# Second attention of a two-layer kernel: transposed outputs, division on Pool, router weights behind the output projection

## The chip, the cores and the metric

The kernel runs on one core of a Trainium2 chip. The metric is the device time of one execution in microseconds (us). A core has five engines that run side by side and wait for each other through semaphores: TensorE (PE in the profile; its weight loads are shown as PEld), VectorE (DVE), ScalarE (ACT), GpSimd (POOL) and SyncE (SP), which here only issues DMA transfers. An engine takes its instructions in order, so an instruction that waits holds up everything behind it on that engine.

## What is computed

The reference runs two layers on `x` of shape (4, 2048, 256): a linear attention, a quantised feed-forward network (FFN), a softmax attention, and a mixture of experts, each followed by a residual sum and a layer norm. The change touches the softmax attention (16 heads of 16 elements) and the router behind it:

```python
scores = jnp.einsum('bhqd,bhkd->bhqk', q, k) / np.float32(np.sqrt(HD))
attn = jax.nn.softmax(scores, axis=-1)
out = jnp.einsum('bhqk,bhkd->bhqd', attn, v)
out = out.transpose(0, 2, 1, 3).reshape(b, s, NH * HD)
return out @ wo.T
...
x = _layernorm(x + _L1_attn_ref(x, ...), axis=-1)
...
router_logits = jnp.einsum('gth,he->gte', x.astype(jnp.float32), w_router.astype(jnp.float32))
```

## The kernel before

`make_plan` writes one list of steps by hand. Every engine's program walks through that list and does its part of each step, so the list sets the order on every engine and on SP's queue. Steps are named by short strings: `S`, `M`, `c2`, `fo` and so on; each engine has a function of that name if it has a part in the step.

The second attention works on 16 groups `n` (a batch of 2048 tokens and four heads), each in four blocks `qc` of 512 queries, each block in 16 steps of 128 keys. The order inside a step is `ORDER = "SSMMSSVB"`: `S` is a score product whose exponential ScalarE takes into `Pb`; `M` is a score product for a later block, of which VectorE takes only the row maxima (`MR`); `V` is the weighted sum with the values, gathered over 16 steps in PSUM bank 3; `B` is a slot for one background unit, used in every second step (in every step of the last group). `M` has two double banks of PSUM in turn, and a third `M` waits for VectorE to have read the first. At the start of group `n` SP issues the load of group `n + 1` (`fetch_group`: nine transfers into `QS`, `KS` and `VA`); that load waits until the last `V` of group `n - 1` has left the buffers. The loads for the maxima (`fm`, into `QM` and `KM`) come four times a group, one head each.

The values have a column of ones, so a block's output in bank 3 has, for each of four heads, 16 rows of output and in row 16 the sums of the exponentials, with the queries along the free dimension. When the 16th `V` of a block is done, ScalarE copies bank 3 into `Ob` (`c1`). In the step after, `c2` multiplies `Ob` by a selection matrix `sel` on TensorE, which turns it round to queries on partitions and brings the sums alongside; VectorE takes reciprocals (`den`) and writes the quotients into `at2`. The next copy into `Ob` waits for that product.

Background units are of two kinds. `prep_order` makes a batch's queries, keys and values (transposes `pt`, products `pa`, `pp`, `pv`; batch 0 beside the FFN, batches 1 to 3 inside the attention). `finish_order` follows a batch's last group (in the last batch each quarter): for each tile of 128 tokens a transpose of `at2` (`ft`), the output projection and the residual sum into `eb` (`fo`); for four tiles the layer norm (`st2`, `ap2`); then for each tile a transpose of the normed `eb` (`fr`) and the router product into the logits `L` (`fg`). That is 19 units for a quarter, 76 for a batch. In `phase1`, between the first attention and the FFN, weights are folded by small products.

Of the kernel before, what the change touches and what calls it, by code (L numbers as in the profile page):

```python
# [16 lines left out]
P = 128  # L17
NT = 64
D = 256
# [8 lines left out]
LEAD = 10  # L28
KRATE = 40
# [47 lines left out]
def prep_order(b):  # L77

    for c in range(4):
        for k in range(2):  # L80
            yield [("pt", b, c, k)]
        yield ([("pl", *divmod(4 * b + c + 1, 4))] if b and 4 * b + c + 1 < 16 else []) + [("pa", b, c)]
        for w in "qk":
            for ht in range(2):
                yield [("pp", b, c, w, ht)]
            yield [("ps", b, c, w)]
        for j in range(4):
            yield [("pv", b, c, j)]
    yield [("prepared", b)]


def finish_order(b, quarters):
    for q4 in quarters:
        T0 = 16 * b + 4 * q4
        for j in range(4):
            yield ([("fl", T0)] if j == 0 else []) + [("ft", T0 + j)]
            yield [("fo", T0 + j)]
# [3 lines left out]
        for j in range(4):  # L101
            yield [("fr", T0 + j)]
            yield [("fg", T0 + j)]
# [62 lines left out]
def make_plan():  # L166
# [4 lines left out]
    def background():  # L171
        while bg:
# [6 lines left out]
            ready.update(u for u in units if u[0] == "fg")  # L179
# [92 lines left out]
    def output(n, qc):  # L272
        plan.append(("c2", n, qc))
# [12 lines left out]
    for step in range(1025):  # L286
# [12 lines left out]
        for part in ORDER:  # L299
# [8 lines left out]
            elif part == "V" and step:  # L308
# [4 lines left out]
                elif x % 16 == 0 and step > 1:  # L313
                    output(*divmod((step - 2) // 16, 4))
            elif part == "B":
                if st % 2 or n == 15:
                    background()
                if n > 11 and st % 2 == 0 and ("fg", 31) in ready:
                    plan.extend(next(moe, []))
    output(15, 3)  # L320
# [32 lines left out]
A_STAGES = ("S", "R1", "pt", "pa", "pp", "pv", "ft", "fr")  # L353

D_STAGES = ("M", "c2", "fo", "fg", "r6", "r8")


def program(nc, t, ctx):
# [112 lines left out]
    wo1 = take("wo1", [P, 2, 256])  # L471
    wr8 = take("wr8", [P, 2, 8])
    sel = take("sel", [P, 68])
# [6 lines left out]
    pres = take("pres", [P, 2, 512])  # L480
    stack_at = top[0]
# [12 lines left out]
    at2 = [take(f"at2{i}", [P, 16, 256]) for i in range(2)]  # L494
# [3 lines left out]
    aT2 = take("aT2", [P, 2, P])  # L498
    rT2 = take("rT2", [P, 2, P])
    den = take("den", [P, 16])  # L500
# [36 lines left out]
    for e, o in enumerate((0, 8192, 24576, 4096, 12288, 16384, 20480, 28672)):  # L537
# [10 lines left out]
    vdr = dram("vdr", (4, 16, 4, P, P))  # L548

# [16 lines left out]
     pool_ps, pool_R2) = (sem(n) for n in (  # L566
        "pool_setup", "pool_res", "pool_k2", "pool_phi", "pool_q", "pool_pq", "pool_eps",
        "pool_eps1", "pool_rstd", "pool_shift", "pool_wq", "pool_qx", "pool_ps", "pool_R2"))
    (ld_ident, ld_k, ld_v, ld_n, ld_orf, ld_q, ld_o, ld_selq, ld_w, ld_l1, ld_l2, ld_xc, ld_eb, ld_route, ld_rows) = (
        sem(n) for n in ("ld_ident", "ld_k", "ld_v", "ld_n", "ld_orf", "ld_q", "ld_o", "ld_selq", "ld_w", "ld_l1",  # L570
                         "ld_l2", "ld_xc", "ld_eb", "ld_route", "ld_rows"))
    st_clear, st_x1, st_x2, st_parts = (sem(n) for n in ("st_clear", "st_x1", "st_x2", "st_parts"))
# [11 lines left out]
    beside_ffn = lambda step: step[0] in ("pt", "pa", "pp", "pv") and step[1] == 0  # L584
# [32 lines left out]
    def tensor_program(eng):  # L617
# [167 lines left out]
        def phase1():  # L785
# [3 lines left out]
            w.wait_ge(ld_l1, 48)  # L789
# [71 lines left out]
        def pt(b, c, k):  # L861
# [3 lines left out]
            else:  # L865
                w.wait_ge(act_norm, c + 1)
                w.wait_ge(act_fold, 2)
# [6 lines left out]
        def pa(b, c):  # L874
            w.wait_ge(act_A, a_of("pt", b, c, 1))
            w.wait_ge(ld_l2, 80)
# [52 lines left out]
        def c2(n, qc):  # L929
            w.wait_ge(act_Ob, at["c1", n, qc])  # L930
            w.wait_ge(ld_l2, 80)
            o = for_dve("c2", n, qc)
            for i in range(4):
                d = mm(o[:, 68 * i:68 * i + 68], Ob[:, i * P:(i + 1) * P], sel)
            d.then_inc(pe_D, 1)

        def ft(T):
            b, q4 = T // 16, T // 4 % 4
            w.wait_ge(dve_D, d_of("c2", 4 * b + 3, q4 if b == 3 else 3))
            o = for_act("ft", T)  # L940
            for k in range(2):
                d = tr(o[:, k * P:(k + 1) * P], at2[b % 2][:, T % 16, k * P:(k + 1) * P])
            d.then_inc(pe_A, 1)

        def fo(T):
            w.wait_ge(act_A, a_of("ft", T))
            o = for_dve("fo", T)
            mm(o[:, 0:256], aT2[:, 0, :], wo1[:, 0, :], True, False)
            mm(o[:, 0:256], aT2[:, 1, :], wo1[:, 1, :], False, True).then_inc(pe_D, 1)

        def fr(T):
            w.wait_ge(dve_norm, norm_at["ap2", T // 4 * 4])
            o = for_act("fr", T)
            for k in range(2):
                d = tr(o[:, k * P:(k + 1) * P], eb[:, T % 4, k * P:(k + 1) * P])
            d.then_inc(pe_A, 1)

        def fg(T):
            w.wait_ge(act_A, a_of("fr", T))
            o = for_dve("fg", T)  # L960
            mm(o[:, 0:8], rT2[:, 0, :], wr8[:, 0, :], True, False)
            mm(o[:, 0:8], rT2[:, 1, :], wr8[:, 1, :], False, True).then_inc(pe_D, 1)
# [39 lines left out]
        def ed(g, e):  # L1002
# [5 lines left out]
            for s in range(2):  # L1008
                for f in range(8):
# [4 lines left out]
                  "o": o, "phase1": phase1, "tt": tt, "up": up, "dn": dn, "phase2": phase2, "pt": pt, "pa": pa,  # L1014
                  "pp": pp, "pv": pv, "M": M_, "R1": R1, "S": S, "V": V, "c2": c2, "ft": ft, "fo": fo, "fr": fr, "fg": fg,
# [5 lines left out]
    def scalar_program(eng):  # L1021
# [83 lines left out]
        def phase1():  # L1105
# [5 lines left out]
            copy(wkR[0:64, :], bank(6)[0:64, 0:256]).then_inc(act_fold, 1)  # L1111

# [53 lines left out]

        def pp(b, c, qk, ht):
# [864 lines left out]
```

## Time and profile before

| What | Value |
|---|---|
| median of three runs | 5342.49 us (5341.65 to 5348.25) |
| profiled execution, whole time | 5341.11 us |
| its span, first to last instruction | 5339.3 us |
| PE busy in the span | 4647.7 us (87%) |
| DVE busy | 3598.9 us (67%) |
| ACT busy | 2809.5 us (53%) |
| POOL busy | 1101.1 us (21%) |
| score maxima on DVE (L1434) | 2048 of 1219 ns |
| exponentials on ACT (L1188) | 4096 of 597 ns |
| product with `sel` on PE | 512 instructions of 275 ns (median) |

The busy times are shares of one profiled execution. An engine's share is a mean over stages that have different limits, so it is read stage by stage. In rows of the timeline, the first number is the start in us from the beginning of the span, the second the time from the first to the last instruction of the row, and a number in brackets is how long the engine stood idle before it and what ended that. A row `SPq` is SP issuing a transfer: its duration is the time of the issue, not of the data.

### The profile page before, as it was taken

To read this page: it belongs to the slowest core of one execution; us is meant where nothing else is said; L and a number is where in the kernel's file an instruction comes from. 1 tells how busy PE (TensorE), PEld (TensorE's weight loads), DVE (VectorE), ACT (ScalarE), POOL (GpSimd) and SP (SyncE) were. 2 spreads that over 40 slices of the span, in tenths; PEclk is the share of its full clock that TensorE was granted. 3 is DMA by queue.
4 is the path that set the end of the run, shared out by engine and by line. 5 is a ranking of instruction groups with operands and counts; after the bars stand their busy time and mean duration, and the time that the engine had idled before them with its cause. 6 is when DMAs were issued, how large, how long until landed. Compare 5 with 4: busy or idle time off the path is not lost. (4 is left out here: it accounts for less than half of the span.)

```text
span 5339.3 us, 66756 instructions
## 1 busy us (share of the span) xinstructions
PE 4647.7 (87%) x25977; PEld 1764.2 (33%) x25980; DVE 3598.9 (67%) x4247; ACT 2809.5 (53%) x5360; POOL 1101.1 (21%) x1031
## 2 busy tenths in 40 slices
PE   4878887999979999999999999999989999896560
PEld 2434443656642222222222222222222222224440
DVE  2344445877877778887778887778868778741034
ACT  1222222333326778877677777677766667671010
POOL 4333223354421110002100001100000010100536
PEclk7899998999989999999999999999999999997785
DMA  3010000011212311112221112221121112103267
GB/s 109 21 52 21 24 16 8 12 56 63 75 52 92 109 70 60 37 64 101 84 78 55 53 64 99 80 79 53 57 64 48 52 46 71 45 21 128 75 105 131
DMA packets 225584, 337.75 MB, mean 63 GB/s; under 512 B 22386, under 2 KB 175744, under 8 KB 223220
## 3 DMA queue, kind: packets, MB, share of 16 engines
q1 hardware_dynamic: 212980, 314.02, 17.5%
q0 software_dynamic: 12288, 19.47, 3.0%
q8 instruction: 204, 3.34, 0.3%
q14 instruction: 112, 0.92, 0.1%
HBM read 232.70 MB, written 114.30 MB: 65 GB/s over the span
## 5 line engine op out<-in xcount | busy, mean ns | idle before, releaser
L1434 DVE TENSOR_REDUCE mx<-ps 128x1 f32<-128x1024 f32 x2048 | 2407.8, 1219 | 538.8 <-PE ps L621 497.3
L1188 ACT ACTIVATE Pb<-ps 128x512 f32<-128x512 f32 x4096 | 2193.4, 597 | 571.1 <-PE ps L621 538.5
L621 PE MATMUL ps<-QS,KS 98*128 98x512 bf16 x4096 | 1264.9, 388 | 58.3 <-ACT Pb L1188 36.1
L621 PE MATMUL ps<-Pb,VA 128*32 128x512 f32 x8192 | 1108.5, 614 | 0.1
L621 PE MATMUL ps<-KM,QM 64*128 64x512 bf16 x4096 | 671.2, 393 | 81.8 <-DVE mx L1434 69.6
L621 PEld LDWEIGHTS ps<-QS,KS 98*128 98x128 bf16 x4096 | 283.9, 99 | 1027.5 <-ACT Pb L1188 789.6
L1693 POOL CAST mrow<-mres 16x128 bf16<-16x128 f32 x64 | 18.3, 286 | 1940.8 <-ACT mres L1025 1940.8
L621 PEld LDWEIGHTS ps<-KM,QM 64*128 64x128 bf16 x4096 | 170.6, 93 | 629.7 <-issue 296.4
L621 PEld LDWEIGHTS ps<-Pb,VA 128*32 128x32 f32 x8192 | 162.0, 108 | 393.7 <-issue 392.7
L621 PE MATMUL ps<-wdT,hT 128*128 128x256 f32 (+1 forms) x768 | 196.1, 398 | 18.4 <-DVE X L1419 16.4
L1317 DVE TENSOR_TENSOR phi<-ps,ns 128x1024 f32<-128x1024 f32 x64 | 78.2, 1222 | 190.2 <-PE ps L621 190.1
L1570 DVE SCALAR_TENSOR_TENSOR XF<-yb,gk,XF 128x256 f32<-128x256 f32 x128 | 62.0, 484 | 194.1 <-DMA yb<-eo,sloti 139.9
L1643 POOL TENSOR_SCALAR vpe<-mv 128x4 f32<-128x4 f32 x64 | 15.1, 235 | 793.7 <-DVE mv L1275 793.2
L621 PE MATMUL ps<-wgT,xqT 128*128 128x352 f32 x512 | 173.0, 483 | 0.0
L621 PE MATMUL ps<-wo_e,h 128*80 128x256 f32 x512 | 126.9, 410 | 48.5 <-ACT h L1233 28.3
L621 PEld LDWEIGHTS ps<-wdT,hT 128*128 128x128 f32 (+1 forms) x768 | 141.7, 193 | 74.1 <-issue 48.6
L1042 ACT ACTIVATE phi<-phi 128x1024 f32<-128x1024 f32 x64 | 67.6, 1057 | 186.8 <-DVE phi L1317 186.8
L621 PE MATMUL ps<-wuT,xqT 128*128 128x352 f32 x512 | 162.3, 460 | 0.0
L1726 POOL DMA_INDIRECT yb<-eo,sloti x128 | 136.5, 1067 | 114.8 <-issue 94.3
L1707 POOL DMA_INDIRECT xin<-XF,sloti x128 | 125.9, 983 | 143.4 <-DMA XF<-x2d 103.1
L1350 DVE RECIPROCAL rB<-ps 128x512 f32<-128x512 f32 x28 | 94.0, 3357 | 86.8 <-PE ps L621 86.8
L1682 POOL CAST parts<-pres 128x1024 bf16<-128x1024 f32 x32 | 37.4, 1168 | 496.3 <-ACT pres L1025 490.6
(220 smaller groups left out, 4823.9 us busy)
## 6 DMA issues: line engine op xcount, KB each, us to landing
QM<-qd SPq DMA_DIRECT2D x128, 256.0 KB
KM<-kd SPq DMA_DIRECT2D x128, 256.0 KB
qd<-parts SPq DMA_DIRECT2D x96, 256.0 KB, 2.6
kd<-parts SPq DMA_DIRECT2D x96, 256.0 KB, 2.9
QS<-qd SPq DMA_DIRECT2D x64, 384.0 KB
KS<-kd SPq DMA_DIRECT2D x64, 384.0 KB
vdr<-vst SPq DMA_DIRECT2D x64, 256.0 KB, 2.8
XF<-x2d SPq DMA_DIRECT2D x32, 512.0 KB
```

The costliest lines, as they stand in the source:

```text
L621: return eng.matmul(out, a, b, start=start, stop=stop, skip_group_check=skip)
L1042: eng.activation(phi[n % 3], phi[n % 3], ACT.Exp, bias=0.0, scale=1.0).then_inc(act_phi, 1)
L1188: eng.activation(Pb[(u - 1) % 9], o, ACT.Exp, bias=0.0, scale=0.25).then_inc(act_A, 1)
L1317: eng.tensor_tensor(phi[n % 3].rearrange("p (a b) -> p a b", a=16), bank(1, 2).rearrange("p (a b) -> p a b", a=16), wide(ns[C % 2][:, j, : ...
L1350: eng.reciprocal(f["rB"], bank(b7)).then_inc(dve_rec, 1)
L1434: eng.tensor_reduce(mx4[qc % 2][:, 4 * i + q, h:h + 1], o, AX, ALU.max).then_inc(dve_D, 1)
L1570: eng.scalar_tensor_tensor(out=XF[i][:, j, :], in0=yb[y], scalar=gk[:, k, T0 + j:T0 + j + 1], in1=XF[i][:, j, :], op0=ALU.mult, op1=ALU.ad ...
L1643: eng.tensor_scalar(vpe[:, i, :], mv[:, i, :, 1], EPS_LN, None, ALU.add).then_inc(pool_eps, 1)
L1682: eng.tensor_copy(parts[:, 0, :, :], pres).then_inc(pool_ps, 1)
L1693: eng.tensor_copy(mrow[0:16, 0, :], mres[0:16, :]).then_inc(pool_R2, 1)
L1707: eng.indirect_dma_start(out=xin[g][:, :], out_offset=bass.IndirectOffsetOnAxis(ap=sloti[:, k, T:T + 1], axis=0), in_=XF[i][:, j, :], in_o ...
L1726: eng.indirect_dma_start(out=yb[y], out_offset=None, in_=eo[g][:, :], in_offset=bass.IndirectOffsetOnAxis(ap=sloti[:, k, T:T + 1], axis=0) ...
```

## The change

The output of a block is no longer turned round. `c2`, `sel` and `at2` go. Instead, in steps of their own after the copy into `Ob`, spread over the block: SP loads the four rows of sums from `Ob` into `pk` (128 x 16, `oa`), VectorE takes reciprocals in place (`ob`), SP writes them to DRAM (`rd`, `oc`) and reads them back to all partitions of their head (`den`, `od`), Pool multiplies `Ob` by `den` (`oe`), and SP stores the rows into `aTb`, where the features lie on partitions as the output projection wants them (`og`). So `ft` goes too. The output projection has eight more columns, `wo` times the router weights less their mean, so that `fo` also gives a part of the logits; the other part comes from `px`, a product of the attention's transposed input with the same centred router weights, in the preparation. VectorE adds the two, and `ap2` scales the logits by the reciprocal deviation. `fr` and `fg` go. `phase1` gets the products that fold the weights.

```diff
+OUT = {0: "oa", 2: "ob", 3: "oc", 5: "od", 7: "oe", 9: "og"}
...
 def prep_order(b):
...
+        yield [("px", b, c)]
...
 def finish_order(b, quarters):
...
-            yield ([("fl", T0)] if j == 0 else []) + [("ft", T0 + j)]
-            yield [("fo", T0 + j)]
+            yield ([("fl", T0)] if j == 0 else []) + [("fo", T0 + j)]
         yield [("st2", T0)]
         yield []
         yield [("ap2", T0)]
-        for j in range(4):
-            yield [("fr", T0 + j)]
-            yield [("fg", T0 + j)]
...
 def make_plan():
...
-                elif x % 16 == 0 and step > 1:
-                    output(*divmod((step - 2) // 16, 4))
+                elif x % 16 in OUT and step > 16:
+                    output(OUT[x % 16], *divmod((step - 2) // 16 - (x % 16 > 0), 4))
...
     def tensor_program(eng):
...
         def phase1():
...
+            w.wait_ge(ld_l2, 64)
+            w.wait_ge(dve_vst, 3)
+            for k in range(2):
+                d = mm(bank(7)[:, 0:8], lat[:, 0:P], wr8[:, k, :], k == 0, k == 1)
+            d.then_inc(pe_fold, 1)
+            w.wait_ge(dve_vst, 4)
+            w.wait_ge(act_fold, 2)
+            for o in range(2):
+                for k in range(2):
+                    d = mm(bank(6)[:, 8 * o:8 * o + 8], wo1d[:, k, o * P:(o + 1) * P], wrc[:, k, :], k == 0, k == 1)
...
+        def px(b, c):
+            w.wait_ge(act_A, a_of("pt", b, c, 1))
+            w.wait_ge(dve_vst, 4)
+            o = for_act("px", b, c)
+            for j in range(4):
+                for k in range(2):
+                    d = mm(o[:, 8 * j:8 * j + 8], x2T[:, k, j * P:(j + 1) * P], wrc[:, k, :], k == 0, k == 1)
+            d.then_inc(pe_A, 1)
+        def fo(T):
+            b, q4 = T // 16, T // 4 % 4
+            w.wait_ge(ld_at, 64 * at["og", 4 * b + 3, q4])
+            w.wait_ge(act_fold, 3)
+            o = for_dve("fo", T)
             for k in range(2):
+                d = mm(o[:, 0:264], aTb[b % 2][:, k, T % 16 * P:(T % 16 + 1) * P], wo1[:, k, :], k == 0, k == 1)
...
     def scalar_program(eng):
...
         def c1(n, qc):
...
-            if x > 1:
-                w.wait_ge(pe_D, d_of("c2", *divmod(x - 2, 4)))
+            w.wait_ge(ld_at, 64 * (x - 1))
             copy(Ob, bank(3)).then_inc(act_Ob, 1)
...
     def vector_program(eng):
...
         def phase1():
...
+            eng.memset(lat[:, 0:P], 1.0 / D).then_inc(dve_vst, 1)
+            w.wait_ge(pe_fold, 3)
+            eng.tensor_tensor(wrc, wr8, bank(7)[:, 0:8].unsqueeze(1).to_broadcast([P, 2, 8]), ALU.subtract).then_inc(dve_vst, 1)
...
+        def ob(n, qc):
+            x = at["ob", n, qc]
+            w.wait_ge(ld_pk, 64 * x)
+            eng.reciprocal(pk, pk).then_inc(dve_den, 1)
...
     def pool_program(eng):
...
+        def oe(n, qc):
+            w.wait_ge(act_Ob, at["c1", n, qc])
+            w.wait_ge(ld_den, 16 * at["oe", n, qc])
+            eng.tensor_tensor(Ob, Ob, den, ALU.mult).then_inc(pool_at, 1)
...
     def sync_program(eng):
...
+        def oa(n, qc):
+            x = at["oa", n, qc]
+            w.wait_ge(act_Ob, x)
+            w.wait_ge(st_rd, 16 * (x - 1))
+            for i in range(4):
+                load(pk[32 * i:32 * i + 32, :], Ob[32 * i + 16:32 * i + 17, :]).then_inc(ld_pk, 16)
+        def oc(n, qc):
+            x = at["oc", n, qc]
+            w.wait_ge(dve_den, x)
+            w.wait_ge(ld_den, 16 * (x - 1))
+            load(rd.rearrange("h (a b) -> (h a) b", b=16), pk).then_inc(st_rd, 16)
+        def od(n, qc):
+            x = at["od", n, qc]
+            w.wait_ge(st_rd, 16 * x)
+            w.wait_ge(pool_at, x - 1)
+            load(den, rd.unsqueeze(1).to_broadcast([4, 32, 512])).then_inc(ld_den, 16)
+        def og(n, qc):
+            b, g = divmod(n, 4)
+            x, r = at["og", n, qc], 64 * (g % 2)
+            w.wait_ge(pool_at, x)
+            if b > 1:
+                w.wait_ge(pe_D, d_of("fo", 16 * (b - 2) + 15))
+            for i in range(4):
+                load(aTb[b % 2][r + 16 * i:r + 16 * i + 16, g // 2, 512 * qc:512 * qc + 512], Ob[32 * i:32 * i + 16, :]).then_inc(ld_at, 16)
```

## Rows read from the trace of the kernel before

**Rows 1.** windows view, attention stage: busy us (instructions) by engine, clock, DMA share, rate
```profile
1640.00:4815.00 3175.00, 3039.64 (x17825) 804.98 (x17825) 2489.05 (x2696) 2305.03 (x4441) 296.43 (x379) 0.98 0.20 65
```

**Rows 2.** timeline, first steps of a block: start, duration, engine, line, names
```profile
2069.00 0.60 ACT L1025 ACTIVATE Ob<-ps 128x512 f32<-128x512 f32 x1 [0.16 <-PE ps L621]
...
2070.48 1.07 PE L621 MATMUL ps<-Pb,VA 128*32 128x512 f32 x8
...
2071.48 1.11 PE L621 MATMUL ps<-sel,Ob 128*128 128x68 f32 x8
...
2074.45 1.06 PE L621 MATMUL ps<-Pb,VA 128*32 128x512 f32 x8
...
2076.42 2.36 DVE L1434 TENSOR_REDUCE mx<-ps 128x1 f32<-128x1024 f32 x2 [0.62 <-PE ps L621]
...
2077.06 1.06 PE L621 MATMUL ps<-Pb,VA 128*32 128x512 f32 x8
```

**Rows 3.** windows view, instructions on `Ob` alone: eight, nine and three blocks
```profile
2026.20:2374.50 348.30, 8.87 (x64) 7.74 (x64) 4.78 (x8) 1.00 0.15 49
...
2740.70:3169.10 428.40, 9.97 (x72) 8.71 (x72) 5.38 (x9) 1.00 0.15 49
...
4659.90:4809.60 149.70, 3.39 (x25) 2.97 (x25) 1.79 (x3) 1.00 0.06 19
```

**Rows 4.** timeline, router product of one tile
```profile
3979.17 0.61 PE L621 MATMUL ps<-wr,rT 128*128 128x8 f32 x4
```

**Rows 5.** timeline at a group's end: `Ob` copy, group load, what follows
```profile
3970.10 0.60 ACT L1025 ACTIVATE Ob<-ps 128x512 f32<-128x512 f32 x1 [0.16 <-PE ps L621]
...
3970.14 0.75 SPq L1863 DMA_DIRECT2D QS<-qd  x1
...
3978.53 1.94 SPq L1865 DMA_DIRECT2D VA<-vdr  x1
...
3980.51 16.01 SPq L1883 DMA_DIRECT2D tri<-in_tri  x1
...
3983.87 1.07 PE L621 MATMUL ps<-Pb,VA 128*32 128x512 f32 x8
...
3997.52 0.43 SPq L1886 DMA_DIRECT2D iot<-in_iot  x1
...
4001.75 0.29 DVE L1486 CAST trib<-tri 128x256 bf16<-128x256 f32 x1 [18.80 <-DMA iot<-in_iot]
...
4005.87 1.93 PE L621 MATMUL ps<-Pb,VA 128*32 128x512 f32 x8
```

**Rows 6.** timeline of SP's queue: another group load and the next transfer
```profile
2025.50 0.75 SPq L1863 DMA_DIRECT2D QS<-qd  x1
...
2047.86 8.04 SPq L1853 DMA_DIRECT2D QS<-mrow  x8
```

**Rows 7.** windows view, DMA during a group load and during head loads
```profile
2042.00:2051.00 9.00, 9.00 (x58) 1.93 (x51) 8.09 (x8) 7.04 (x15) 0.99 (x3) 1.00 0.42 147
...
2099.00:2139.00 40.00, 39.75 (x245) 9.50 (x241) 35.39 (x36) 32.10 (x61) 0.99 (x3) 1.00 0.26 100
```

**Rows 8.** windows view, granted clock after the wait of rows 5
```profile
4003.00:4008.00 5.00, 4.25 (x15) 0.67 (x16) 4.41 (x7) 1.09 (x2) 0.00 (x0) 0.50 0.00 0
```

**Rows 9.** a small load by itself, issue to landing (`sel`)
```profile
DMA to landing us min/median/max: 2.6/2.6/2.6
```

**Rows 10.** timeline of SP, second head load of a set
```profile
2105.75 1.04 SPq L1845 DMA_DIRECT2D QM<-qd  x2
```

**Rows 11.** timeline, start of the FFN: first quantiser step, last weight product
```profile
882.92 1.16 DVE L1257 TENSOR_REDUCE fs<-X 128x64 f32<-128x1024 f32 x1
...
888.40 1.11 PE L621 MATMUL ps<-eb 128*64 128x128 f32 x4 [0.77 <-ACT wqR L1025]
```

**Rows 12.** timeline after the attention: last `Ob` copy, last logits copy
```profile
4808.89 0.60 ACT L1025 ACTIVATE Ob<-ps 128x512 f32<-128x512 f32 x1 [1.19 <-PE ps L621]
...
4846.92 0.17 DVE L1472 COPY L<-ps 128x8 f32<-128x8 f32 x1 [1.91 <-PE ps L621]
```

More of the change, by code:

```diff
@@ L178, in background @@
             prepared.update(u[1] for u in units if u[0] == "prepared")
-            ready.update(u for u in units if u[0] == "fg")
+            ready.update(u for u in units if u[0] == "ap2")
             return
@@ L269, in make_plan, with output @@
     plan.append(("phase2",))
-    def output(n, qc):
-        plan.append(("c2", n, qc))
+    def output(part, n, qc):
+        plan.append((part, n, qc))
+        if part != "og":
+            return
         if n == 15:
@@ L317, in make_plan @@
                     background()
-                if n > 11 and st % 2 == 0 and ("fg", 31) in ready:
+                if n > 11 and st % 2 == 0 and ("ap2", 28) in ready:
                     plan.extend(next(moe, []))
-    output(15, 3)
+    for part in OUT.values():
+        output(part, 15, 3)
     while bg:
@@ L470, in program @@
     wvb = wkR
-    wo1 = take("wo1", [P, 2, 256])
+    wo1 = take("wo1", [P, 2, 264])
+    wrc = take("wrc", [P, 2, 8])
+    pk = take("pk", [P, 16])
     wr8 = take("wr8", [P, 2, 8])
-    sel = take("sel", [P, 68])
     eb = take("eb", [P, 4, 256])
@@ L493, in program @@
     Pb = [take(f"Pb{i}", [P, 512]) for i in range(8)] + [Pb9]
-    at2 = [take(f"at2{i}", [P, 16, 256]) for i in range(2)]
+    aTb = [take(f"aTb{i}", [P, 2, 2048]) for i in range(2)]
     low3 = top[0]
@@ L583, in program @@
     d_of = lambda *step: d_no[step]
-    beside_ffn = lambda step: step[0] in ("pt", "pa", "pp", "pv") and step[1] == 0
+    beside_ffn = lambda step: step[0] in ("pt", "pa", "px", "pp", "pv") and step[1] == 0
     a_bank = lambda step: bank(6 if beside_ffn(step) else (a_no[step] - 1) % 3)
@@ L927, in V @@
             d.then_inc(pe_V, 1)
[L929 to L934, printed above, removed]
-            d.then_inc(pe_D, 1)
[L937 to L962, printed above, removed]
+        def fo(T):
+            b, q4 = T // 16, T // 4 % 4
+            w.wait_ge(ld_at, 64 * at["og", 4 * b + 3, q4])
+            w.wait_ge(act_fold, 3)
+            o = for_dve("fo", T)
+            for k in range(2):
+                d = mm(o[:, 0:264], aTb[b % 2][:, k, T % 16 * P:(T % 16 + 1) * P], wo1[:, k, :], k == 0, k == 1)
+            d.then_inc(pe_D, 1)
         def r6(g):
@@ L1111, in phase1 @@
             copy(wkR[0:64, :], bank(6)[0:64, 0:256]).then_inc(act_fold, 1)
+            w.wait_ge(pe_fold, 4)
+            copy(wo1[:, :, 256:264], bank(6)[:, 0:16].rearrange("p (a b) -> p a b", a=2)).then_inc(act_fold, 1)
         def tt(T):
@@ L2000, in layout @@
     a["rot"] = f(r.transpose(1, 0, 2).reshape(P, 256))
-    s = np.zeros((P, 68), np.float32)
-    for h in range(4):
-        for i in range(16):
-            s[32 * h + i, 16 * h + i] = 1.0
-        s[32 * h + 16, 64 + h] = 1.0
-    a["sel"] = s
     tri = np.zeros((P, 256), np.float32)
```

84 lines of the change are left out of this document (35 added, 49 removed).

## The prediction

> **What bounds the kernel now.** I read the page first (its slices by engine show which stage is long), then the windows of the long stage, then the timeline of single steps, and last the timeline of SP's queue, because the change puts new waits there. The stage from about 1640 to 4815 us is the second attention, and TensorE is busy in 3039.64 of its 3175 us, at a granted clock of 0.98; VectorE has 2489.05 and ScalarE 2305.03 [rows 1]. So work taken off TensorE here comes off the time. But the margin is thin. An ordinary step, from one weighted sum (V) to the next, takes 2077.06 - 2074.45 = 2.61 us, and in it VectorE has two score maxima that take 2.36 us [rows 2]. TensorE has room for only two of these maxima tiles ahead of VectorE, so whenever VectorE waits for something else, TensorE stops about one step later. The chain of work that ended last tells little here: it runs through the combination of the experts' outputs at the very end, which the change does not touch.
>
> **The sum that is removed.** (1) The product with `sel`, with its division on VectorE. The step with it takes 2074.45 - 2070.48 = 3.97 us, an ordinary one 2.61 [rows 2]: 1.36 us a block, of which 1.11 is the product itself and the rest VectorE's division that the next maxima wait for. 63 blocks lie inside the attention: 86 us. The reciprocal that stays on VectorE is the same size as before (128x16) and fits into the 0.25 us a step that VectorE has over; if that cover is gone it costs at most that much a block, 16 us.
> (2) The finish of a batch. Nine blocks with finish units take 428.4 us, or 47.60 each, eight bare blocks 348.3, or 43.54 each [rows 3]. At eight background units a block that is 4.06 / 8 = 0.51 us a unit, 39 us for the 76 units of a batch. The change leaves 28 units (16 output products, 4 x 3 others). At the mean price these cost 14 us; they are the heavier ones, so the upper end is twice that, 28. I take 19, a gain of 20 a batch, 58 us over the first three batches (bounds 33 to 75).
> (3) In the last group 16 steps have 16 background slots, and a quarter's finish falls from 19 units to 7. Its three blocks take 149.7 us, 49.9 each [rows 3]. Nine fewer units that fit a block, at 0.51, give 4.6 a block: 14 us.
> (4) Behind the last block. From the copy of its output (4808.89) to the last logits (4846.92) pass 38 us [rows 12], because two quarters' finish is left over. After the change one is left, but behind a chain of four transfers; a small one takes 2.6 us to land [rows 9], so 10.4, plus some 10 issues and the Pool product, then four output products and the normalisation: about 28. I take a gain of 10 (bounds a loss of 10, a gain of 20).
>
> **What is added on TensorE.** A router product for one tile takes 0.61 us [rows 4]; `px` does four at once, so up to 2.4, taken as 2 because neighbours overlap. Twelve `px` lie in the attention (24 us), four beside the FFN, where TensorE is also the busy engine (8 us; bounds 0 to 10). At the start of the FFN VectorE now waits in `phase1` for a product that comes behind the one at 888.40 to 889.51, ahead of the quantiser that began at 882.92 [rows 11]. That moves the quantiser by about 7 us; other work already held its successor for part of that, so 4 is taken (bounds 0 to 8).
> So without waits the change is worth 86 + 58 + 14 + 10 - 24 - 8 - 4 = 132 us, and the kernel would take 5341 - 132 = 5209.
>
> **The waits that are added.** Per block there are now four hops in series: SP issues four loads into `pk` (in the step of V number 0), VectorE waits for them and takes the reciprocal (V number 2), SP stores it (3), SP waits for that and loads it back over all partitions (5), Pool multiplies (7), SP stores the result into `aTb` (9). The next copy into `Ob` is 16 steps away, 42 us, so the later hops have room. The first has not. Behind `ob` on VectorE stand all the maxima of the following steps, and TensorE waits for those at once.
> When does VectorE come to `ob`? It follows the pair of maxima at 2076.42, which ends 2078.78; the block's copy into `Ob` began at 2069.00 [rows 2]. So 9.8 us after the copy begins. In most blocks `pk` lands in time: four issues of about 0.6 us and a landing of 2.6 [rows 6, 9] make some 5 us.
> **Not at the end of a group.** There SP's queue holds the load of a later group's queries, keys and values (nine transfers, 4 MB) in the same step and ahead of `oa`, as its buffers come free with the same V; at 3970.10 and 3970.14 one sees copy and first transfer begin together, and the ninth issue ends at 3980.47 [rows 5]. SP's very next transfer, a small one, needed 16.01 us to be issued: until 3996.52, 26.4 us after the copy began [rows 5]. At another group load, begun at 2025.50, the first of eight tiny transfers was held too: 8.04 us for eight that take about 0.6 each, so the first went out near 2051, again 26 after [rows 6]. So the four `pk` loads will go out between +26.4 and +28, and land at +29 to +31.6; in rows 5 the last of three loads issued up to 3997.95 released VectorE at 4001.75, +31.6. I take +30. VectorE, there at +9.8, waits 20.2 us.
> **The price of such a wait** stands in the same rows: there VectorE waited 18.80 us for a table, and from V at 3983.87 to V at 4005.87 passed 22.0 us instead of 2.61, so 19.4 lost [rows 5]. In the 5 us after it TensorE's granted clock was 0.50, that is 1.2 GHz, after it had stood idle [rows 8]; that is taken as 2 us more. So 20.2 + 2 = 22 us a wait. It recurs at the end of each of the groups 0 to 13 (14 of the 16 group loads are issued there). At one of them the wait of rows 5 is paid already; it merges with the new one but starts earlier, in the first step, since its logits are ready earlier: about 10 more. 13 x 22 + 10 = 296.
> **Beside the head loads.** The loads for the maxima, 1 MB a head, run at 100 GB/s [rows 7], 10.5 us each; the second of a set was issued at 2105.75 [rows 10], 7 us before that block's copy (2069.00 + 43.54). It ends about 4 to 7 us behind the copy, `pk` lands 2 later, against 9.8: a wait of 0 to 3 in 15 blocks. I take 1 each, 15 us.
> The sum: 5209 + 296 + 15 = 5520 against the profiled execution's 5341.1 (span 5339.3); the median shown, 5342.49, is 1.4 higher, so 5521.
>
> **Where the Trainium skill bears on this.** While the group load ran alone, the DMA engines' share was 0.42 and head loads had 0.26 [rows 7]: neither used all sixteen. The Trainium skill (DMA: Bandwidth & Descriptors, Why a DMA increments its semaphore by 16 and not by 1) says that a DMA from SP runs on the lowest-numbered engines, as many as divide its slowest dimensions; by that `pk`'s loads share engines with the group load, and the trace agrees. The same page (Queues, rings and completion order) says that completion is not FIFO per issuing engine. Taken by itself that speaks against the wait, and the first rival is what it would do here.
>
> **Rivals.** (a) The `pk` loads are not held by the group load. Then SP issues them at +10.4 to +12.8 and they land near +15; VectorE waits about 5 us, of which TensorE covers two or three: 14 x 3 = 42. 5209 + 42 + 15 = 5266, faster than before. For it: the load leaves more than half of the DMA engines idle [rows 7]. Against it: both transfers that followed such a load in SP's queue were held for 26 us [rows 5, 6]. It decides at a landing of +20: a wait of 10.4 there, two of it covered, times 14 eats the 117 us that are left of the gain.
> (b) The wait is there but half hidden, TensorE making up for it in steps that follow. At 10 a wait, 13 x 10 + 5, it gives 5209 + 135 + 15 = 5359. Against it: 0.25 us a step over on VectorE [rows 2], and rows 5, where nothing was made up.
> (c) The chain is late in other blocks also: the store behind a head load, Pool and SP late, so that ScalarE's next copy into `Ob` waits for `aTb`. If the 15 blocks with head loads lose 10 us each instead of 1: 5520 + 135 = 5655. Against it: 42 us of room, and the chain of such a block worked out to about 33.
>
> **How the numbers follow.** Chances: the forecast 0.78, (a) 0.12, (b) 0.04, (c) 0.06. The forecast's own range: a wait priced at 17 (19 long, a step made up) with the gains at 160 gives 5341 - 160 + 13 x 17 + 8 + 15 = 5425; priced at 25 with the gains at 105 and the head loads at 45 it gives 5341 - 105 + 325 + 12 + 45 = 5618. So 5425 to 5618 is the forecast's own range. With (a) left out at 0.12, the range reaches down to 5400 for the upper part of (b) and up to 5630 for the lower part of (c), and holds the time with about 0.81. Measured differences under 0.2% can't be told from none. Faster is (a), 0.12; within 0.2% a piece of (b), 0.02; slower 0.86.
>
> **What would show it.** VectorE should show 14 long waits, before `ob`'s reciprocal, for DMA `pk`, 18 to 22 us each, and TensorE as many gaps behind maxima; the page's TensorE digits should fall in every fourth block, with granted clock below full. The step with V number 0 should be as short as the others. `px` should take about 2 us. The forecast is wrong if `pk` lands within 10 us of its copy at the group ends, if waits before the reciprocal are spread over all blocks, or if the last stage is longer by more than 20 us.

## The result and the profile after

The kernel after takes 5624.01 us (median of 8 runs, 5619.31 to 5638.1) where the kernel before takes 5346.04 (8 runs, 5340.97 to 5348.25): a ratio of 1.0528, 95% interval 1.0516 to 1.0539. It is slower by 278 us; 179 were forecast. The profiled execution of after took 5627.74 us, with a span of 5625.9.

The attention stage of after, in the windows view (columns as in [rows 1]):

```profile
1640.00:5100.00 3460.00, 2984.03 (x17051) 716.85 (x17049) 2441.13 (x2460) 2283.15 (x4338) 375.00 (x442) 0.93 0.21 67
```

Against [rows 1] TensorE has 56 us less work and VectorE 48 less, and yet the stage is longer by some 280 us and the granted clock has fallen from 0.98 to 0.93. The work went, and waits came. VectorE's waits of the stage, in the waits view (line, what it waited for: us in total, times, longest):

```profile
DVE mx L1430 <- PE ps L623: 473.9, 802, 8.0
DVE pk L1445 <- DMA pk<-Ob: 278.3, 22, 23.9
DVE eb L1451 <- DMA eb<-x1d: 132.5, 12, 28.7
...
DVE trib L1477 <- DMA iot<-in_iot: 31.1, 1, 31.1
```

The second line is the wait that was forecast. The third was not forecast. The fourth is the wait of [rows 5] for `iot` (18.80 us there), which starts earlier here, as forecast. The end of a group, in the timeline (as in [rows 5]), taken from ScalarE, SP, VectorE and TensorE:

```profile
2044.58 0.60 ACT L1024 ACTIVATE Ob<-ps 128x512 f32<-128x512 f32 x1 [0.16 <-PE ps L623]
...
2044.62 0.80 SPq L1859 DMA_DIRECT2D QS<-qd  x1
...
2053.04 2.81 SPq L1861 DMA_DIRECT2D VA<-vdr  x1
2055.89 17.20 SPq L1869 DMA_DIRECT2D pk<-Ob  x4
...
2050.65 2.36 DVE L1430 TENSOR_REDUCE mx<-ps 128x1 f32<-128x1024 f32 x2 [0.27 <-PE ps L623]
2075.50 0.25 DVE L1445 RECIPROCAL pk<-pk 128x16 f32<-128x16 f32 x1 [22.50 <-DMA pk<-Ob]
...
2054.92 0.60 PE L623 MATMUL ps<-QS,KS 98*128 98x512 bf16 x2
2076.89 0.61 PE L623 MATMUL ps<-KM,QM 64*128 64x512 bf16 x2 [21.37 <-DVE mx L1430]
```

Copy and group load begin together; SP has the ninth transfer out at 2055.85 and then needs until 2073.1 for four small ones, 28.5 us behind the copy. VectorE comes to the reciprocal at +8.4 and leaves it at +31; in the 11 group ends where no other wait comes first it leaves it at +29.8 to +32.3, after 19.1 to 23.9 us of waiting. TensorE stands from about 2055.5. During the wait, after it, and when the block runs again (windows view):

```profile
2054.00:2075.00 21.00, 1.52 (x10) 0.19 (x10) 0.00 (x0) 1.98 (x4) 0.00 (x0) 0.63 0.52 151
2076.00:2082.00 6.00, 4.59 (x16) 0.67 (x16) 4.22 (x4) 1.08 (x2) 0.00 (x0) 0.50 0.14 45
2084.00:2114.00 30.00, 30.00 (x186) 6.54 (x179) 26.82 (x25) 25.16 (x48) 0.98 (x3) 1.00 0.03 6
```

TensorE, VectorE and ScalarE do next to nothing for 21 us, and in the next 6 us the granted clock is 0.50, that is 1.2 GHz; then it is full again.

**Where the time went, block by block.** A block is here the time from one copy into `Ob` to the next; 63 of them are numbered from 0, and a group ends in the blocks 3, 7, ... 55 (14 of them). Read from the timelines of both kernels: up to the first copy +2.0 us; the 14 group-end blocks +285.3 together; the other 49 blocks -4.8; behind the last copy +4.1. That is the 286.6 by which the span grew. A bare block (with no background unit in it) went from 43.55 to 42.20 us.

The new wait for `eb` lies in two of the group-end blocks (23 and 39) and in six others. The one of block 23, from SP and VectorE:

```profile
2904.97 17.10 SPq L1869 DMA_DIRECT2D pk<-Ob  x4
2922.11 0.59 SPq L1897 DMA_DIRECT2D eb<-x1d  x1
...
2926.18 0.42 DVE L1451 TENSOR_TENSOR eb<-ps,eb 128x256 f32<-128x256 f32 x1 [28.07 <-DMA eb<-x1d]
...
2933.99 0.24 DVE L1445 RECIPROCAL pk<-pk 128x16 f32<-128x16 f32 x1
```

In this block the load of `eb` stands behind the held `pk` loads. VectorE comes to `eb` first, which takes the wait; the reciprocal behind it has none any more. Block 24, the next one, has no group end, and yet VectorE waits 14.12 us there:

```profile
3014.04 1.22 SPq L1841 DMA_DIRECT2D KM<-kd  x2
3015.30 0.61 SPq L1901 DMA_DIRECT2D x2d<-eb  x1
3027.81 0.37 SPq L1897 DMA_DIRECT2D eb<-x1d  x1
...
3031.65 0.42 DVE L1451 TENSOR_TENSOR eb<-ps,eb 128x256 f32<-128x256 f32 x1 [14.12 <-DMA eb<-x1d]
```

Here SP is not held by a load. `eb` is one buffer, and its next load may go out only when the last quarter's store from it (`x2d`) has landed. SP's own waits (waits view, 3012 to 3029) say so:

```profile
SPq L1897 <- DMA x2d<-eb: 11.9, 1, 11.9
```

In the kernel before, the eight units of `fr` and `fg` lay between that store and the next load, and the load went out 39.9 us after the store:

```profile
2787.17 0.36 SPq L1877 DMA_DIRECT2D x2d<-eb  x1
...
2827.10 0.38 SPq L1873 DMA_DIRECT2D eb<-x1d  x1
```

The change takes these units out, so the load waits for the store, and VectorE for the load. Block 40 is the same. In block 49 the load goes out right behind four transfers of head loads and VectorE is released 16 us later; in 60 and 61 it stands behind the stores into `aTb`.

### The profile page after: what moved, and what is told of

It reads as the page before. It is cut to its first block and busy times, and to the rows that moved or that the text cites. A ratio compares the mean times of both kernels' runs of the same rounds, so it can differ in the third digit from the quotient of the medians.

```text
span 5625.9 us, 65638 instructions
## 1 busy us (share of the span) xinstructions
PE 4581.2 (81%) x25221; PEld 1676.2 (30%) x25224; DVE 3553.7 (63%) x4009; ACT 2783.0 (49%) x5249; POOL 1185.6 (21%) x1095
## 5 line engine op out<-in xcount | busy, mean ns | idle before, releaser
L623 PE MATMUL ps<-Pb,VA 128*32 128x512 f32 x8192 | 1123.4, 621 | 0.1
L623 PEld LDWEIGHTS ps<-QS,KS 98*128 98x128 bf16 x4096 | 263.3, 98 | 1168.9 <-ACT Pb L1194 925.6
L1641 POOL TENSOR_TENSOR Ob<-Ob,den 128x512 f32<-128x512 f32 x64 | 81.3, 1271 | 2072.3 <-DMA den<-rd 2072.3
L623 PE MATMUL ps<-wdT,hT 128*128 128x256 f32 (+1 forms) x768 | 195.3, 397 | 20.3 <-DVE X L1415 15.4
L1445 DVE RECIPROCAL pk<-pk 128x16 f32<-128x16 f32 x64 | 15.8, 246 | 278.3 <-DMA pk<-Ob 278.3
L1451 DVE TENSOR_TENSOR eb<-ps,eb 128x256 f32<-128x256 f32 x64 | 27.2, 425 | 213.7 <-DMA eb<-x1d 148.3
```

Of the source, the lines that this page charges most:

```text
L623: return eng.matmul(out, a, b, start=start, stop=stop, skip_group_check=skip)
L1445: eng.reciprocal(pk, pk).then_inc(dve_den, 1)
L1451: eng.tensor_tensor(eb[:, T % 4, :], o[:, 0:256], eb[:, T % 4, :], ALU.add)
L1641: eng.tensor_tensor(Ob, Ob, den, ALU.mult).then_inc(pool_at, 1)
```

## The experiments

Theory: SyncE (SP in the rows) can't issue `pk`'s loads, nor `eb`'s in the blocks 23 and 39, while it puts out a long load; VectorE waits, and the maxima stand behind it. Rivals: the DMA engines, not the queue, hold the loads; or the wait is covered and the loss is the late chain. Ratios are to the kernel before on the same chip. The waits are VectorE's from 1640 to 5100 us (5000 in e9 to e11, 4900 in e12). In e1 and in e3 to e10 that holds one more wait for `eb`, behind the last copy (6.8 to 25.3 us); in after it lies beyond.

| kernel | us | ratio, 95% interval | wait for pk | wait for eb |
|---|---|---|---|---|
| after | 5624.0 | 1.0528 (1.0516 to 1.0539) | 278.3 | 132.5 |
| e1_other_queue | 5436.7 | 1.0144 (1.0127 to 1.0161) | 7.9 | 149.8 |
| e2_wait_alone | 5648.2 | 1.0547 (1.0529 to 1.0564) | 326.9 | 5.7 |
| e3_later | 5472.4 | 1.0216 (1.0191 to 1.0240) | 74.8 | 168.3 |
| e4_eb_early | 5597.8 | 1.0451 (1.0434 to 1.0469) | 333.3 | 16.9 |
| e5_spread | 5394.4 | 1.0072 (1.0042 to 1.0101) | 56.3 | 130.0 |
| e6_both | 5339.6 | 0.9979 (0.9966 to 0.9993) | 77.7 | 15.2 |
| e7_on_pool | 5491.4 | 1.0262 (1.0231 to 1.0293) | on Pool | 157.3 |
| e8_pool_spread | 5280.2 | 0.9870 (0.9838 to 0.9903) | on Pool | 24.0 |
| e9_group_pool | 5386.2 | 1.0088 (1.0064 to 1.0112) | 96.4 | 128.8 |
| e10_loads_pool | 5241.1 | 0.9814 (0.9790 to 0.9837) | 66.6 | 6.9 |
| e11_before_spread | 5308.3 | 0.9939 (0.9920 to 0.9958) | none | 9.5 |
| e12_before_loads_pool | 5286.8 | 0.9897 (0.9880 to 0.9913) | none | none |

**The wait alone, put into the kernel before.**

```diff
+ plan.append(("oa", ...))        # x == 0, as in the change
...
+ plan.append(("ob", ...))        # x == 2
...
+ def ob(n, qc):                  # VectorE
+     w.wait_ge(ld_pk, 64 * x)
+     eng.reciprocal(pk, pk).then_inc(dve_pk, 1)
...
```

> The kernel before (5346 us) with the pk loads and the reciprocal on pk alone, at the places that the change gives them; the quotients that the kernel uses come from the old selection product, so the pk path changes no result. Theory: the wait alone costs 13 x 22 at the group ends and 15 to 28 behind the head loads, so 5346 + 300 to 315 = about 5650 (5620 to 5670); VectorE waits for pk about 280 us. The terms that the forecast took as gains (132) are then left, and the missed wait for eb (about +87) is not in this kernel. Rival (the wait is hidden in part by the lead that TensorE's products have): under 5500.

Measured 5648.2 where 5650 was expected, ratio 1.0547: 292 us by the ratio, 302 by the medians. The blocks that end a group, the one with the old wait for `iot` left out, lose 272.5 us together, 21.0 each (16.2 to 23.5); the forecast said 22. That settles the price of the wait, and with it that nothing of it is made up: the second rival of the forecast, a half-hidden wait, is out.

**The same loads from another queue.**

```diff
...
- sync:    for i in range(4): load(pk[32 * i:32 * i + 32, :], Ob[32 * i + 16:32 * i + 17, :]).then_inc(ld_pk, 16)
+ scalar:  for i in range(4): eng.dma_start(pk[32 * i:32 * i + 32, :], Ob[32 * i + 16:32 * i + 17, :]).then_inc(ld_pk, 16)
```

> The changed kernel (5624 us), with the four pk loads of each block issued by ScalarE on its own queue instead of SyncE; nothing else differs. Theory (SyncE's queue): the loads are late because SyncE cannot issue them while it is still putting out the nine transfers of the group load. From another queue VectorE's waits for pk fall from 278 us to under 60, the blocks at the group ends lose about 20 us each, and the time falls by 13 x 20 = 260 to about 5365 (5345 to 5430: the rest of the chain, store, spread and aTb, still stands behind the group load and can make the next Ob late by some us a group). Rival (the DMA engines are taken by the group load, whoever issues): the waits stay near 20 us at each group end and the time within 15 us of 5624. Second rival (the loss is not the pk wait but the later release of Ob): the pk waits go and the time stays.

Measured 5436.7, just past the range, ratio 1.0144; by the ratio (5423) 205 us less than after, where 260 was expected. The timeline at a group's end, from ScalarE's queue, SP's queue and VectorE:

```profile
2025.83 0.60 ACT L1024 ACTIVATE Ob<-ps 128x512 f32<-128x512 f32 x1 [0.16 <-PE ps L623]
...
2027.48 0.51 ACTq L1207 DMA_DIRECT2D pk<-Ob  x1
...
2028.02 1.96 ACTq L1207 DMA_DIRECT2D pk<-Ob  x3
...
2025.87 0.79 SPq L1866 DMA_DIRECT2D QS<-qd  x1
...
2034.65 1.80 SPq L1868 DMA_DIRECT2D VA<-vdr  x1
2036.55 15.65 SPq L1875 DMA_DIRECT2D rd<-pk  x1
...
2035.24 0.24 DVE L1452 RECIPROCAL pk<-pk 128x16 f32<-128x16 f32 x1
```

The same four loads go out in the middle of the group load and have landed at the latest 5.3 us later, before VectorE comes to them: no idle time stands at the reciprocal. SP's next transfer, now the store into `rd`, takes over the 15.65 us. So it is the issue in SP's queue that is held, and not the data on the DMA engines. The Trainium skill (DMA: Bandwidth & Descriptors, Issuing engines are not separate DMA queues) says that issuing from several engines saves only the time on the sequencer, "which is usually small relative to the DMA itself". By the trace that time was the whole matter here: 15 to 17 us of issue for a load that lands in 5. What was missed in the expectation: bare blocks take 43.2 us instead of 42.2, so the four issues on ScalarE's queue, 2.5 us a block, cost 1 us in each (TensorE waits there 0.8 us for an exponential; a bare block of after has no such wait). Taken for all blocks, as an estimate, that is 63 us; without them the ratio's 205 would be 268, about what was expected. TensorE still waits 2.2 to 4.2 us at six group ends for rows of `QS`, because the rest of the chain stays behind the group load. The wait for `eb` is left as it was, in the blocks 23 and 39 too: its load is still SP's.

**The reciprocal five steps later**, so that a held load has more time.

```diff
- OUT = {0: "oa", 2: "ob", 3: "oc", 5: "od", 7: "oe", 9: "og"}
+ OUT = {0: "oa", 7: "ob", 8: "oc", 9: "od", 11: "oe", 12: "og"}
```

> The changed kernel with the reciprocal five steps later (at step 7 of a block instead of 2, the store, spread, division and aTb loads at 8, 9, 11, 12); the pk loads stay where they are. A step is 42.2 / 16 = 2.64 us. Theory (VectorE's queue stands while the load is held until about 23 us after the step): each long wait shortens by 5 x 2.64 = 13 us, the short ones behind head loads go, so 5624 - 13 x 13 - 27 = about 5428 (5400 to 5470), pk waits about 110 us instead of 278. Rival (what costs is that the chain to Ob ends late): no gain, or a loss, since every link is later.

Measured 5472.4 (5461 by the ratio), at the end of the range. The long waits fall from 22.5 to 9.2 us, by the 13 that five steps are worth, and those behind head loads go. The rest is the price of lateness: `eb` is waited for 29 us longer (161.4 against 132.5 up to the last copy), and ScalarE waits eleven times, 31.0 us, for `aTb` before it can copy into `Ob`:

```profile
ACT Ob L1024 <- DMA aTb<-Ob: 31.0, 11, 4.5
```

None of these eleven lies in a group-end block. So the room in the chain, which the forecast called 42 us a block, is used up by a delay of 13 in some of the other blocks.

**The load of `eb` ahead of the first output product.**

```diff
+ yield [("fl", T0)]
+ yield []
+ yield []
  for j in range(4):
-     yield ([("fl", T0)] if j == 0 else []) + [("fo", T0 + j)]
+     yield [("fo", T0 + j)]
```

> The changed kernel with the eb load of each quarter in a background unit of its own, three units (six steps) ahead of the first fo product; nothing else differs. Theory (the forecast missed that VectorE now waits for eb, since the load and the first product are one unit): of VectorE's 132 us for eb under 30 are left, the blocks that wait for eb alone (24, 40, 49, 50, 60, 61) lose 70 us together and blocks 23 and 39 fall from +35 to the +23 of other group ends, so 5624 - 70 - 23 = about 5531 (5515 to 5570). Rival (the eb waits lie in the shadow of other waits): within 15 us of 5624.

Measured 5597.8; by the ratios 41 us less than after, less than half of what was expected. The wait for `eb` falls from 132.5 to 16.9 us as expected, but the wait for `pk` rises from 278.3 to 333.3: in the blocks 23 and 39 the group-end wait, which had been in the shadow of the `eb` wait, is now seen (21.5 and 21.2 us), and in block 49 `pk` itself is late by 14.5. There the `eb` load stands newly ahead of it in SP's queue; it waited for a store to land, went out at 4328.80, and `pk`'s loads behind it at 4329.21:

```profile
4323.53 1.59 SPq L1844 DMA_DIRECT2D KM<-kd  x2
4328.80 0.36 SPq L1900 DMA_DIRECT2D eb<-x1d  x1
4329.21 3.56 SPq L1872 DMA_DIRECT2D pk<-Ob  x4
...
4342.21 0.25 DVE L1448 RECIPROCAL pk<-pk 128x16 f32<-128x16 f32 x1 [14.53 <-DMA pk<-Ob]
```

In the blocks 23 and 39 the two waits share one cause, and taking one away alone lets the other show. In the last group (blocks 48 to 62) 41.8 us of waits for `eb` go, 11.9 of waits for `pk` come, and yet the blocks are only 4.8 shorter: `eb` hid other waits there. In block 61, where VectorE waited 13.6 for `eb` in after, it now waits 22.5 for TensorE's product. So the sum of the `eb` waits is more than they cost.

**The group load in five pieces**, and that together with the load of `eb` ahead.

```diff
+ FETCH = {11: (0,), 13: (1,), 43: (2,), 45: (3,), 54: (4,)}
...
- plan.append(("fetch", n + 1))                     # step 0, nine transfers
+ for j in FETCH.get(st, ()) if n < 15 else ():
+     plan.append(("fetch", n + 1, j))              # j < 4: one head's QS and KS; 4: VA
...
```

> The changed kernel with the group load cut in five pieces (four of two transfers, one of V) at steps 11, 13, 43, 45 and 54 of the group, so that no pk load stands behind nine transfers; nothing else differs. Theory: VectorE's pk waits fall from 278 us to under 60 and the 14 group-end blocks lose their +285 us, the eb waits at the group ends (28 us each in blocks 23 and 39) with them, those behind head loads (blocks 24, 40, 49, 61, some 60 us) stay: 5624 - 285 = about 5339 (5300 to 5390). Rival (SyncE and the DMA engines move the same bytes, and each piece holds something else): above 5450.

> The group load in five pieces and the eb load in a unit of its own, three units ahead of the first fo product. Theory: the two terms are all that the change pays, so what is left is its gains: 5342 - 132 forecast, + 14 for the tail that did not get shorter, + some 50 us of pk waits behind the head loads and behind the eb load = about 5274 (5235 to 5320), faster than the kernel before by 1 to 2%. Rival (the gains were not there either): 5340 or more.

Measured 5394.4 and 5339.6: the first just past its range, the second past it by 20 and at the edge of its rival's. The group-end blocks of e5 together lose nothing any more (-12.8 us against before, where after had +285.3), so nearly all of the loss is the position of the long load. Two of them do: 23 and 39 still lose 23.5 and 25.2. The expectation had their wait for `eb` go with the long load, but 17 to 18 us of it stay, mostly because the load now waits for the store (SP's wait for `x2d` is 11.6 and 12.1 us there). In e6, with that load ahead, these two lose nothing. But the pieces hold other transfers. In e6 TensorE waits nine times for a buffer whose store stands in SP's queue, in the blocks of the preparation (43.3 us; 15.4 in after), and `pk` is still late behind head loads and `eb`:

```profile
DVE pk L1450 <- DMA pk<-Ob: 77.7, 19, 14.0
...
PE ps L628 <- ACT vst L1029: 43.3, 9, 6.1
```

**The reciprocal on Pool**, alone, and with pieces and `eb` ahead.

```diff
- vector:  eng.reciprocal(pk, pk).then_inc(dve_den, 1)
+ pool:    eng.tensor_tensor(pk, pk, minus, ALU.pow).then_inc(dve_den, 1)     # minus: a tile of -1
...
```

> The changed kernel with the reciprocal of the sums on Pool (a power of -1 against a constant tile) instead of VectorE; the loads stay behind the group load. Theory (the wait costs only because the reductions MR stand behind it on VectorE; Pool is busy 375 of 3460 us): VectorE waits for pk no more, the time falls by the 13 x 22 less what the late chain costs in other places (the run with the loads on ScalarE's queue showed 2.4 to 4.2 us a group end for the rows of QS, and Pool's R2 stands behind the wait here): 5390 (5350 to 5430); the eb waits (132 to 170 us) stay. Rival (Pool's queue hands the wait on: R2 is late, the scores wait for the rows, or Ob is freed late): the group-end blocks still lose over 15 us each, 5550 or more.

> All three: the group load in five pieces, the eb load ahead, and the reciprocal on Pool. Theory: no load that VectorE waits for is left but a few us of eb; 5342 - 132 + 14 + some 20 = about 5244 (5215 to 5290). The difference to the run without Pool is the pk waits behind head loads and eb (30 us). Rival (with the waits gone, TensorE's own order bounds every block and Pool or VectorE does not matter): the same time as the run with the load in pieces and the eb load ahead, within 10 us.

The first missed: 5491.4, where 5390 was expected. VectorE's wait for `pk` is gone, but Pool's is not, and Pool prepares the rows of `QS` that the next scores need. The wait comes out one stage later, at TensorE:

```profile
PE ps L624 <- DVE L L1448: 103.9, 11, 26.8
...
PE ps L624 <- DMA QS<-mrow: 54.3, 8, 9.8
PE ps L627 <- ACT pres L1025: 46.8, 3, 16.1
```

The second line is 8 to 10 us at each of six group ends, the third some 16 in each of the blocks 3, 19 and 35, where Pool's split of prepared queries and keys stands behind the same wait; the first is `eb`. So the rival held in part: the group-end blocks still lose 147.3 us instead of 285.3, of which 67 in the two blocks with the `eb` wait. With the long load out of the way (e8) the same edit is free: 5280.2, within its range and 59 us under e6. Its rival, that Pool or VectorE makes no difference then, falls.

**The long loads on Pool's queue**, first the group load alone, then group and head loads with `eb` ahead.

```diff
- sync:  load(QS[0:96, s, :], qd[...]).then_inc(...)  ... KS, VA    (and QM, KM in e10)
+ pool:  eng.dma_start(QS[0:96, s, :], qd[...]).then_inc(...)  ... KS, VA    (and QM, KM in e10)
```

> The changed kernel with the nine transfers of each group load issued by Pool on its own queue instead of SyncE, in one piece and at the same place of the order; nothing else differs. Theory (the pk and eb loads were late because SyncE could not issue them; the DMA engines that carry the group load leave room): VectorE's pk waits at the group ends go (278 us to under 50, those behind the head loads stay), the eb waits of blocks 23 and 39 with them, those of blocks 24, 40, 49, 60 and 61 stay (some 65 us): 5624 - 285 = 5339, with SyncE's other loads free of the pieces that cost 5394 in the run with five pieces: about 5350 (5315 to 5395). Rival (Pool's issues take as long as SyncE's and Pool's R2 and division stand behind them, or 4 MB in one piece crowd the small loads on the DMA engines): the rows of QS or aTb are late and the group-end blocks still lose over 8 us each: 5450 or more.

> The group loads and the head loads (QM, KM) both issued by Pool, and the eb load in a unit of its own ahead of the first fo product; the reciprocal stays on VectorE. Theory: nothing long is left in SyncE's queue, so neither pk nor eb is waited for beyond some 20 us in all: 5342 - 132 + 14 + 20 + some 20 for Pool's R2 and division behind the issues = about 5264 (5230 to 5300). Rival (Pool is held by the issues as SyncE was, and R2's rows or the division come late): 5350 or more.

Both came within their ranges: 5386.2 and 5241.1. e10 is faster than the kernel before by 1.9% (ratio 0.9814, 0.9790 to 0.9837), the best of all kernels here. Its group end, from Pool, SP and VectorE:

```profile
2016.76 0.65 POOL L1649 DMA_DIRECT2D QS<-qd  x1 [21.77 <-PE ps L626]
...
2021.46 1.26 POOL L1651 DMA_DIRECT2D VA<-vdr  x1
...
2016.79 2.43 SPq L1873 DMA_DIRECT2D pk<-Ob  x4
...
2028.42 0.25 DVE L1448 RECIPROCAL pk<-pk 128x16 f32<-128x16 f32 x1 [3.83 <-DMA pk<-Ob]
```

Pool puts out nine transfers in 6 us and isn't held (the 21.77 in its first row is its wait until TensorE has left the buffers); SP has `pk`'s loads out at 2019.22. But VectorE leaves its wait 9.2 us later, where 5.3 sufficed in e1. That is the share of the rival that blames the DMA engines: while Pool's load moves, their share is 0.78 (second last column; 0.52 during the wait of after), and `pk` is late by some 4 us at the group ends.

```profile
2016.00:2030.00 14.00, 11.30 (x72) 2.60 (x68) 9.37 (x10) 10.15 (x20) 5.97 (x9) 0.96 0.78 165
```

e9 also missed in one point: `eb` was expected in time in the blocks 23 and 39, but is waited for 17.4 and 16.1 us there (28.1 and 28.7 in after). In block 23 SP had issued the load by 2810.75 and VectorE was released at 2827.16, so it was the data that came late, beside Pool's load, and not the issue.

**What is the change's own.** The same moves of loads without the change:

> The kernel before with the group load in the five pieces of the other run; nothing of the change is in it. It asks how much of what the pieces give is the change's own. Theory (in the kernel before only the first routing step waited behind the group load: 18.8 us for iot): 5346 - 18.8 = about 5327 (5315 to 5350), and what the run with all three edits is below that, some 45 us, belongs to the change. Rival (the pieces hold the prepared tiles' stores and the head loads here too): at 5350 to 5380, slower than before.

> The kernel before with the group loads and the head loads issued by Pool, and nothing of the change. It is the control of the run with the same loads on Pool behind the change (5241, ratio 0.9814). Theory: the kernel before gains only what stood behind SyncE's long loads, 18.8 us for iot in block 47 and, as the run of before with the pieces showed, 5.6 to 8.4 us in each of the blocks 3, 19 and 35 (21.6 together), so 5346 - 40 = about 5306 (5290 to 5325, ratio 0.990 to 0.996); the other 60 us or so of 5241 are then the change's own gain. Rival (the gain of that run is the freed SyncE queue alone): 5265 or less.

Measured 5308.3 (ratio 0.9939) and 5286.8 (0.9897), both 19 below what was expected and so just under their ranges. So the kernel before also loses to loads held in SP's queue, by 1.0%: the wait for `iot` in block 47 (20.2 us), and others in the preparation. Against e12, e10 is at 0.9814 / 0.9897 = 0.9916: with the long loads off SP's queue, the change itself, with its `eb` load ahead, is worth 0.8%, some 45 us (0.6 to 1.1% by the two intervals; the two were measured on different chips, each beside the kernel before). Between the first and the last copy, e10 is 43.7 us shorter than e12. Of the rival, that the freed queue is all, a little over half holds. In e10 66.6 us of waits for `pk` are left; without them the gain would be at most 45 + 67 = 112, an estimate that no run tests.

## Why the prediction was right in sign and short in size

The time fell into the range (5400 to 5630), near its upper end; the forecast itself was 103 us too low. By its own steps:

- **TensorE bounds the stage and has no room**: held. A wait of 22.5 us on VectorE left TensorE idle for 21.37. In e2 the 13 group ends lost 272.5 us for 275.5 of waiting, so next to nothing of it is made up.
- **(1) The product with `sel`, 1.36 a block**: held; bare blocks shortened by 1.35.
- **(2) The finish, 20 a batch**: too large, by about half. The blocks 22 to 30 take 427.7 us in e12 and 415.8 in e10, 11.9 less with 9.1 of waits for `pk` in them; so some 21 without these, where 20 + 9 x 1.36 = 32 were forecast. The units that stay were put at 19; in e10 the blocks 22 to 26, where they lie, take 28.6 more than five bare ones, 4.2 of it a wait for `pk`, which leaves 24.4.
- **(3) The last group**: about right; blocks 49 to 62 are shorter by 24.3 in e10 than in e12, with 13.6 of waits for `pk` in them, against 33 forecast (14 and the step's share of 14 blocks).
- **(4) The tail, a gain of 10**: routing's first step begins 33.8 us behind the last copy instead of 38.4, and the experts' first input 5.7 earlier, so half of it was there. At the end the stage is 4.1 longer than before. In e12, with the same code as before in that stage, it is 11.7 longer than in before (542.1 against 530.4), and over all the runs here it varies from 524.5 to 547.7, so that end can't be put down to the change.
- **`px`, 24 us in the attention**: too dear. In e10 the preparation's blocks (0 to 5, 16 to 21, 32 to 37) take 897.1 us against 908.4 in e12, 11.3 less, with some 10 of waits for `pk` in them; 24.5 less by `sel` is due, so `px` costs 3 to 13. Up to the first copy the span grew by 2.0 where 12 was forecast.
- **The wait at a group's end, 22 us**: held, 21.0 in e2; in after, 19.1 to 23.9 of waiting where 20.2 was worked out, and half the clock for 6 us behind the one shown. The group end of [rows 5], put at 10, lost 11.1. The first rival (not held, 5266) fell for the reason given against it, and e1 names it: SP's issue is held, and the DMA engines had room for loads from another queue. The shares of [rows 7] alone don't show that room: they are means over sixteen engines, the trace doesn't say which engine carried what, and from 2036 to 2042, in the same group load, the share was 0.92. The third (late chains at the head loads, 10 us each) didn't come.
- **Beside the head loads, 15**: 27.6 of waiting for `pk` there, in seven blocks.
- **The step that failed is one that was left out.** The forecast costed the finish as TensorE's units and never asked what `fl` loads. Before, `fl` came one unit ahead of the first output product, and eight units behind the store that frees `eb`. The change puts load and use into one unit and takes the eight out. So VectorE waits 132.5 us for `eb`: in 23 and 39, where the load stands in the held queue, 7 us longer than the `pk` wait that it hides; and 69 us in the blocks 24, 40, 49, 50, 60 and 61, where no group ends. There it is not the group load: e5 cuts it up, e9 takes it off SP's queue, and both leave 14 to 16 us in each of 24 and 40. Moving the load three units ahead does it (e4: 16.9 left, 41 us gained).

The forecast's account by blocks, against what was measured: group-end blocks +277 (296 - 14 x 1.36), measured +285.3; the other blocks -100, measured -4.8; up to the first copy +12, measured +2.0; tail -10, measured +4.1. The miss of 95 us sits in the second. In it are at most 69 for `eb` (e4 shows that part of this wait hides others), 13 more at the head loads than forecast and 9 of waits for `pk` in the blocks 49, 59 and 62 of the last group; the finish is short by some 30, and `px` was put 11 to 21 too dear. These are read from different runs, and how the 95 divide among them is not shown.

## What to carry to other kernels

When a new wait is put on an engine, look at what stands ahead of its load in the issuing engine's queue, over the whole period of the loop, and do so for every load that the edit moves closer to its use, not only for the new ones. Ask of each what must have landed before it may go out: work that is taken away may have been the cover of that wait. Here the gain in the bounding engine's work was buried until that queue was clear; the long loads on an idle engine's queue turned a loss of 5.3% into a gain of 1.9%, of which somewhat under half was the change's own. Run the kernel before with the same repair, or the repair's gain is taken for the change's.

## What the runs showed of the hardware

- SP's queue was held behind nine transfers of together 4 MB for 15 to 17 us on the next issue, whatever that was (`tri` [rows 5] 16.01, `pk` 17.20, `rd` 15.65). Pool put out the same nine in 6 us (0.6 each, 1.26 for `VA`) and went on.
- Small loads from ScalarE's queue had landed within 5.3 us of the last issue in the midst of SP's group load (e1); small loads from SP took 9.2 in the midst of Pool's (e10).
- SP waited 11.9 us for the store of `eb` that it had issued behind a head load (block 24 of after).
- Four issues on ScalarE's queue, 2.5 us a block, cost 1 us of a block of 42.2, though ScalarE is busy for only two thirds of the stage: TensorE waits 0.8 us for an exponential behind them (e1).
- Pool's power on 128x16 took 2.90 us (e7) where VectorE's reciprocal takes 0.25.
